# An attention and mixture-of-experts layer on eight cores: query blocks of 64, a third bank for scores, another order of the first pairs, no padding matmuls

## The chip, the cores and the metric

The kernel runs on all 8 cores of one Trainium2 chip, one program with other data on each core. The metric is the device time of the slowest core, in microseconds, as the median of runs. The engines are named as the profile names them: PE (matmul), PEld (its weight loads), DVE (vector), ACT (scalar), POOL (GpSimd), SP (the queue that issues most DMAs).

## The reference

For x of shape (4, 512, 128), 16 heads of width 8, float32:

```python
def attn(n):                               # n = layernorm(x), no gain
    q, k, v = n @ Wq + bq, n @ Wk + bk, n @ Wv + bv          # per head
    scores = q @ k.T / sqrt(8)
    scores = where(causal_mask, -1e9, scores)
    return concat(softmax(scores) @ v) @ Wo + bo
x = x + attn(layernorm(x))
h = sigmoid(layernorm(x) @ W_enc + b_enc) @ W_s2c + b_s2c    # 256, then 64 wide
gate = top2 of softmax(h @ Wr + br), scaled to sum 1         # 8 experts
e = sum_e gate_e * (relu(h @ W1[e] + b1[e]) @ W2[e] + b2[e])
x = x + layernorm(sigmoid(e @ W_c2s + b_c2s) @ W_dec + b_dec) * ln_g + ln_b
```

## The kernel before

Two cores share a sequence of 512 rows. Each core computes the keys and values of all 512 rows and the output of 256 of them, its own queries: two tiles of 128. Its rows are ordered own tile, other tile, own, other, so that for the causal mask the first query tile needs only the first 256 keys and the second needs all 512.

Every engine walks the same list of steps, made by `schedule()`, and does its part of each; semaphores order them. What is early in the list stands early in every engine's queue, and each queue is served in order. The steps are:

- `stats1`, `norm1`, `xT`: layer norm of x on DVE (line 894 writes `xn`), square roots on ACT, transposes on PE. POOL meanwhile fills constants: `masks()`, `shifted_units()`, then `selectors()` (the small tables `sel`, `number`, `gate` of the expert stage).
- `k`, `q`, `v`: projections. Keys and queries are split in three bf16 parts (`k_high`, `k_mid`, `k_low`). The parts are brought to the layout of the scores in two ways: for heads 0 to 5 by matmuls (`ksel`, `qsel`) whose result DVE or ACT copies out (lines 384 and 386); for heads 6 to 15 by DMAs (`stack()`, line 312): 9 for the keys, issued by SP and ACT, and 9 for the queries, issued by POOL. Behind its key DMAs SP issues the loads of `rows` and of `w_ffn` (lines 415 and 416). The first matmul of head 6, step `("max", 3, 0)`, waits until all 18 have landed.
- For each of 8 pairs of heads: `max` (three units; PE computes scores by query, DVE adds the mask and takes the row maximum, line 967), `split` (POOL cuts the maxima in two bf16 parts, lines 506 and 508), `negmax` (PE turns them, ACT copies them as extra rows of the queries, line 567), `score` (units X, X, Y: PE computes scores by key with the maximum subtracted, ACT takes the exponential, line 574, POOL zeroes what is masked, line 497), and `pv` (PE multiplies with the values, four heads side by side in `ps_v`, one step for each tile of keys).
- The list gives one pair's `max` two turns ahead of its `score` (table `ORDER`); the first pairs have an order of their own (`FIRST_PAIRS`). `PADS` puts matmuls of ones in front of some first maxima; `fill` steps are such matmuls elsewhere, `FILLS` says how many.
- `ctx_out` (ACT copies `ps_v`, line 577), `ctx_tok`, `ctxT`, `out_proj`, then the second norm and the experts. `ffn_setup` (matmuls into `ps_a`, two DVE operations at lines 955 and 957) prepares two biases.

PSUM has eight banks: three `ps_a` for maxima, two `ps_b` for scores, two `ps_v`, one `ps_m`. A score unit waits until the exponential of the unit that last used its bank is done. The four banks `ps_s` of `ksel` and `qsel` are the two `ps_b` and the two `ps_v`.

Of the kernel before, what the change touches and what calls it, by code (L numbers as in the profile page):

```python
# [21 lines left out]
A_BANKS, B_BANKS, V_BANKS, M_BANKS = 3, 2, 2, 1  # L22
# [8 lines left out]
HC = HID // P  # L31
GH = 4
# [11 lines left out]
END_ROWS = MAX_ROWS + 2  # L44
# [11 lines left out]
for _name, _n in (("wo", D), ("w_enc", HID), ("w_s2c", HC * 2 * M), ("w_dec", HC * D), ("wr", E), ("w1", E * EH // 2),  # L56
                  ("b1", E), ("w2", E * M), ("b2", E // 2), ("w_c2s", HID), ("b_enc", HC), ("b_c2s", HC),
                  ("b_s2c", 1), ("bv", 1)):
    FFN[_name] = (sum(n for _, n in FFN.values()), _n)
# [17 lines left out]
def key_tiles(g):  # L77
# [5 lines left out]
FILLS = (2, 14, 8, 0, 10, 2, 5)  # L83
# [5 lines left out]
FIRST_PAIRS = (("ksel", 0), ("ksel", 1), ("qsel", 0), ("qsel", 1), ("max", 0, 0), ("ksel", 2), ("max", 0, 1),  # L89
               ("qsel", 2), ("max", 0, 2), ("split", 0), ("ksel", 3), ("qsel", 3), ("max", 1, 0), ("ksel", 4),  # L90
               ("max", 1, 1), ("qsel", 4), ("negmax", 0), ("max", 1, 2), ("split", 1), ("ksel", 5),
               ("qsel", 5), ("score", 0, 0), ("score", 0, 1), ("score", 0, 2), ("negmax", 1), ("max", 2, 0), ("score", 1, 0), ("max", 2, 1), ("score", 1, 1),
               ("max", 2, 2), ("split", 2), ("score", 1, 2), ("max", 3, 0), ("max", 3, 1), ("negmax", 2), ("max", 3, 2),
               ("split", 3))
# [6 lines left out]


SETUP_AFTER = ("score", 5, 0)
# [5 lines left out]
def schedule():  # L109
# [4 lines left out]
    for turn in range(2, PAIRS + 2):  # L114
        for kind, part, ahead in ORDER:
# [3 lines left out]
            if kind == "pv":  # L119
# [22 lines left out]
def build(nc, a, out):  # L142
# [10 lines left out]
    with ExitStack() as ctx:  # L153
# [14 lines left out]
        ps_s = (ps_b[0], ps_b[1], ps_v[1], ps_v[0])  # L168
# [11 lines left out]
        number = sb("number", [P, TQ, E, 2])  # L180
        sel = sb("sel", [P, 2, M])
# [16 lines left out]
        w2 = column(w_ffn, FFN, "w2").rearrange("p (e m) -> p e m", e=E)  # L198


        x_all = sb("x_all", [P, KT, D])
        x_own = x_all[:, 0:KT:2, :]
# [50 lines left out]
        rows_in = sem("rows_in")  # L253
        ffn_in = sem("ffn_in")
# [5 lines left out]
        sel_set = sem("sel_set")  # L260
# [132 lines left out]
        def _(sp):  # L393
# [30 lines left out]
        def _(pool):  # L424
# [38 lines left out]
            def selectors():  # L463

                nc.gpsimd.memset(sel[:, :, :], 0.0).then_inc(sel_set, 1)
                nc.gpsimd.memset(gate[:, :, :, :], 0.0).then_inc(sel_set, 1)
                pool.wait_ge(sel_set, 2)
                for pair in range(E // 2):
                    for i in range(2):
                        strip = sel[STRIP * pair:STRIP * pair + STRIP, i, :]  # L470
# [659 lines left out]
```

## Time and profile before

| | |
|---|---|
| median of 3 runs (lowest to highest) | 71.76 us (71.46 to 71.81) |
| the profiled execution | 71.71 us |
| its span, slowest core (core 7) | 70.0 us |
| spans of the eight cores | 67.7 to 70.0 us |
| PE, DVE, ACT, POOL busy, core 7 | 57.8, 37.7, 40.2, 26.0 us |

A span is the time from the first to the last instruction of one core; the profiled execution's own time is 1.71 us above the largest. Busy times overlap. The trace holds all eight cores; core 7 is the slowest, and its mean granted PE clock is 0.970 of full.

### The profile page before, as it was taken

How to read it: one execution, taken by the hardware profiler on the slowest of the kernel's cores; microseconds unless marked ns; L12 is line 12 of the kernel's file. 1: busy time of each engine (PE TensorE's matmuls, PEld its weight loads, DVE VectorE, ACT ScalarE, POOL GpSimd, SP SyncE). 2: the span in 40 equal slices, each digit the busy share in tenths (PEclk: the TensorE clock that was granted, in tenths of full speed). 3: DMA queues.
4: the chain of work that ended last, by engine and by line, in shares of the span. 5: the costliest groups of instructions: out<-in, count | busy, mean ns of one | idle time of the engine just before them, and what ended most of it. 6: DMA issues, size and time to landing. Idle time of an engine off the chain costs nothing. (4 is left out here: it accounts for less than half of the span.)

```text
span 70.0 us, 1416 instructions; the slowest of 8 cores (67.7 to 70.0 us)
## 1 busy us (share of the span) xinstructions
PE 57.8 (83%) x471; PEld 34.6 (49%) x471; DVE 37.7 (54%) x141; ACT 40.2 (57%) x80; POOL 26.0 (37%) x90
## 2 busy tenths in 40 slices
PE   3983899979997686999999899969649979999600
PEld 2752679536563452435365435456437754464500
DVE  0089347859565498888675630330620098381460
ACT  2638258048558773698793997226994265603910
POOL 5999568991205243353855354300004000000000
PEclk9999757999999999999999999999999999999997
DMA  0795200455448810000000000000000000000002
GB/s 0 224 133 111 90 0 7 147 137 172 150 122 307 352 55 0 0 0 9 0 0 0 5 0 0 9 0 0 0 0 0 0 0 0 0 0 9 0 0 75
DMA packets 2707, 3.70 MB, mean 53 GB/s; under 512 B 492, under 2 KB 2276, under 8 KB 2548
## 3 DMA queue, kind: packets, MB, share of 16 engines
q1 hardware_dynamic: 1820, 2.94, 14.4%
q0 software_dynamic: 432, 0.37, 2.1%
q10 hardware_dynamic: 448, 0.30, 1.5%
q8 instruction: 4, 0.07, 0.3%
q14 instruction: 3, 0.02, 0.2%
HBM read 2.37 MB, written 0.13 MB: 36 GB/s over the span
## 5 line engine op out<-in xcount | busy, mean ns | idle before, releaser
L967 DVE CUSTOM_DVE_ANT_0 masked_scores<-ps_a,mask 128x512 bf16<-128x512 f32 (+1 forms) x32 | 16.8, 556 | 6.2 <-PE ps_a L627 5.9
L574 ACT ACTIVATE px<-ps_b 128x512 f32<-128x512 f32 x16 | 9.3, 596 | 4.7 <-PE ps_b L627 4.5
L627 PE MATMUL ps_v<-ones 128*128 128x256 bf16 x61 | 9.4, 309 | 1.1 <-DVE ones L903 1.1
L627 PE MATMUL ps_b<-qs,ks 102*128 102x256 bf16 (+1 forms) x64 | 9.1, 247 | 1.3 <-ACT qs L567 0.7
L627 PE MATMUL ps_a<-ks,qs 102*128 102x512 bf16 (+1 forms) x32 | 8.9, 329 | 0.4 <-DVE qs L386 0.4
L627 PEld LDWEIGHTS ps_v<-ones 128*128 128x128 bf16 x61 | 6.7, 111 | 2.6 <-DVE ones L903 1.1
L627 PEld LDWEIGHTS ps_b<-qs,ks 102*128 102x128 bf16 x64 | 4.8, 97 | 5.2 <-ACT qs L567 2.0
L529 ACT ACT_TABLE_LOAD x5 | 6.4, 1283 | 1.4 <-PEq L1103 1.3
L497 POOL TENSOR_SCALAR_AFFINE_SELECT px<-px 128x128 f32<-128x128 f32 x16 | 4.7, 292 | 6.5 <-ACT px L574 6.4
L312 POOL DMA_DIRECT2D qs<-q_parts x9 | 5.3, 597 | 0.2 <-issue 0.2
L574 ACT ACTIVATE py<-ps_b 128x512 f32<-128x512 f32 x8 | 4.8, 598 | 0.5 <-PE ps_b L627 0.3
L627 PE MATMUL ps_v<-px,vp 128*32 128x256 f32 x64 | 4.9, 390 | 0.0
L567 ACT CAST qs<-ps_m 4x512 bf16<-4x512 f32 x7 | 4.0, 578 | 1.2 <-PE ps_m L627 1.0
L506 POOL CAST mx_parts<-mx 128x4 bf16<-128x4 f32 x8 | 1.5, 189 | 8.5 <-DVE mx L967 8.5
L627 PEld LDWEIGHTS ps_a<-ks,qs 102*128 102x128 bf16 x32 | 2.7, 96 | 3.8 <-issue 3.1
L521 POOL TENSOR_TENSOR x_all<-x,rows 128x256 f32<-128x256 f32 x1 | 0.7, 722 | 8.0 <-ACT x L588 8.0
L497 POOL TENSOR_SCALAR_AFFINE_SELECT py<-py 128x256 f32<-128x256 f32 x8 | 3.3, 407 | 1.0 <-ACT py L574 1.0
L384 ACT CAST ks<-ps_b 96x512 bf16<-96x512 f32 x3 | 1.7, 582 | 3.0 <-PE ps_b L627 3.0
L630 PE MATMUL ps_a<-ident,xn 128*128 128x128 f32 x6 | 1.2, 287 | 2.7 <-DVE xn L894 2.7
L606 ACT ACTIVATE spikes<-ps_a,w_ffn 128x256 f32<-128x256 f32 x3 | 1.4, 474 | 3.4 <-PE ps_a L627 3.4
L627 PE MATMUL ps_v<-py,vp 128*32 128x128 f32 x64 | 3.2, 283 | 0.0
L627 PE MATMUL ps_a<-ones 128*128 128x256 bf16 x18 | 3.1, 274 | 0.0
(151 smaller groups left out, 104.2 us busy)
## 6 DMA issues: line engine op xcount, KB each, us to landing
w_ffn<-in_w_ffn SPq DMA_DIRECT2D x1, 1101.0 KB, 7.9
ks<-k_parts SPq DMA_DIRECT2D x7, 80.0 KB
qs<-q_parts POOLq DMA_DIRECT2D x9, 40.0 KB, 3.2
rows<-in_rows SPq DMA_DIRECT2D x1, 260.0 KB, 6.0
ks<-in_zeros SPq DMA_DIRECT2D x1, 240.0 KB
w_attn<-in_w_attn SPq DMA_DIRECT2D x1, 193.0 KB, 3.9
ks<-k_parts ACTq DMA_DIRECT2D x2, 80.0 KB
x_all<-in_x SPq DMA_DIRECT2D x1, 128.0 KB, 2.8
```

Of the source, the lines that this page charges most:

```text
L312: eng.dma_start(tile[first:first + GAP * (DK - 1) + 1:GAP, EARLY:, :], parts[0:LATE * DK, part, :]).then_inc(done, 16)
L384: o = copy(ks[0:ENDS, i, :], ps[0:ENDS, :])
L497: nc.gpsimd.affine_select(out=v, in_=v, compare_op=ALU.is_ge, fill=0.0, base=0, pattern=[[0, v.shape[1]], [1, P]], channel_multiplier=-1). ...
L506: nc.gpsimd.tensor_copy(mx_parts[:, pair, :, :, 0], v).then_inc(nm_split, 1)
L521: nc.gpsimd.tensor_tensor(x_own, x1[:, :, :], ln_b.unsqueeze(1).to_broadcast([P, TQ, D]), ALU.add).then_inc(x1_lnb, 1)
L529: nc.scalar.activation(unused[:, n:n + 1], eps[:, :], function)
L567: nc.scalar.copy(*max_rows(s[1], ps)).then_inc(freed(s), 1)
L574: nc.scalar.activation(dst, ps_b[m % B_BANKS][:, :], ACT.Exp, scale=QSCALE).then_inc(probs, 1)
L606: nc.scalar.activation(spikes[:, c, :], ps[:, 0:NQ], ACT.Tanh, bias=bias[:, c:c + 1], scale=0.5).then_inc(freed(s), 1)
L627: return nc.tensor.matmul(*args, start=start, stop=stop)
L630: return nc.tensor.transpose(dst, src, unit[0:src.shape[0], 0:src.shape[0]])
L967: o = nc.vector.tensor_tensor_reduce(out=masked_scores[:, h0 + n, c:c + w], in0=ps[:, w * n:w * n + w], in1=mask[:, c:c + w], scale=1.0, s ...
```

## The change

Queries are owned in blocks of 64: a core's rows are ordered own block, other block, four times, so each tile of 128 keys holds one own and one other block, and its own two tiles of queries are still 128 rows each. A tile of keys `kt` then needs only queries from column 64 `kt` on. Score units shrink from 512 columns to 448 (X) and 384 (Y), the products with the values from 256, 256, 128, 128 columns to 256, 192, 128, 64; the `max` units keep their sizes. The masks take six POOL operations instead of two, and now wait for the end of the first layer norm (`xn_ready`); the tables `sel` and `number` come with `w_ffn` from memory instead of being built. The own rows are loaded a second time, to a tile of their own. The banks become three `ps_b` and one `ps_v`, so that the second half of the heads can go into `ps_v` only after `ctx_out` of the first.

```diff
-A_BANKS, B_BANKS, V_BANKS, M_BANKS = 3, 2, 2, 1
+A_BANKS, B_BANKS, V_BANKS, M_BANKS = 3, 3, 1, 1
-FILLS = (2, 14, 8, 0, 10, 2, 5)
+FILLS = (2, 6, 0, 0, 10, 2, 5)
-PADS = {("max", 1, 0): 2, ("max", 1, 1): 4, ("max", 1, 2): 4, ("max", 2, 0): 2, ("max", 2, 1): 2, ("max", 2, 2): 2,
-        ("max", 3, 0): 2}
+PADS = {}
...
-                steps += {("pv", G // 2, 0): [("ctx_out", 0)], ("pv", G - 1, 0): [("ctx_tok", 0)]}.get(s, [])
+                steps += {("pv", G // 2 - 1, KT - 1): [("ctx_out", 0)], ("pv", G - 1, 0): [("ctx_tok", 0)]}.get(s, [])
...
-                if steps[-1] == SETUP_AFTER:
-                    steps.append(("ffn_setup",))
-    steps += [("ctx_out", 1), ("ctx_tok", 1)]
+    steps += [("ctx_out", 1), ("ctx_tok", 1), ("ffn_setup",)]
...
-        ps_s = (ps_b[0], ps_b[1], ps_v[1], ps_v[0])
+        ps_s = (ps_b[0], ps_b[1], ps_b[2], ps_v[0])
...
+            own = a["x"].rearrange("(t u two r) d -> u two r t d", u=2, two=2, r=BLOCK)
+            for u in range(2):
+                sp.dma_start(x_own[BLOCK * u:BLOCK * u + BLOCK, :, :], own[u, 0]).then_inc(x_own_in, 16)
             sp.dma_start(rows[:, :], a["rows"].partition_broadcast(P)).then_inc(rows_in, 16)
...
                 pool.wait_ge(mask_set, 2)
+                pool.wait_ge(xn_ready, KT)
...
-                    own = mask[:, S - NQ * t:S - NQ * t + P]
-                    nc.gpsimd.affine_select(out=own, in_=own, compare_op=ALU.is_ge, fill=MASKED, base=0,
-                                            pattern=[[-1, P]], channel_multiplier=1).then_inc(mask_set, 1)
+                    c = S - NQ * t
+                    for u in range(2):
+                        own = mask[BLOCK * u:BLOCK * u + BLOCK, c + P * u:c + P * u + BLOCK]
+                        pool.wait_ge(mask_set, 3 + 3 * t + u)
+                        nc.gpsimd.affine_select(out=own, in_=own, compare_op=ALU.is_ge, fill=MASKED, base=0,
+                                                pattern=[[-1, BLOCK]], channel_multiplier=1).then_inc(mask_set, 1)
+                    pool.wait_ge(mask_set, 5 + 3 * t)
+                    nc.gpsimd.memset(mask[0:BLOCK, c + P:c + NQ], MASKED).then_inc(mask_set, 1)
...
             shifted_units()
-            selectors()
...
-                    nc.scalar.activation(dst, ps_b[m % B_BANKS][:, :], ACT.Exp, scale=QSCALE).then_inc(probs, 1)
+                    if what == "X":
+                        dst, src = px[:, h, 0:7 * BLOCK], ps[:, 0:7 * BLOCK]
+                    else:
+                        dst = py[:, h:h + 2, 0:3 * BLOCK]
+                        src = ps[:, :].rearrange("p (h t) -> p h t", h=2)[:, :, 0:3 * BLOCK]
+                    nc.scalar.activation(dst, src, ACT.Exp, scale=QSCALE).then_inc(probs, 1)
...
-                    if g == 2 and i == 0:
-                        pe.wait_ge(s_freed[2], len(ring_s) // S_BANKS)
+                    if g == G // 2 and i == 0:
+                        pe.wait_ge(ctx_sb, 1)
...
-                if kind == "v":
-                    ps = full(dve, s)
+                if kind == "v_out":
+                    ps = full(dve, ("v",))
```

`FIRST_PAIRS` is also rewritten, with `v_out` (the copy of the values out of PSUM) as a step of its own. In PE's queue, from the fills behind the projections to the third unit of maxima, before (`ps_v<-ones` are fills, `k_parts,same` is `ksel`, `q_parts,shift` is `qsel`, `ps_a<-ks,qs` is `max`):

```order
L627 MATMUL ps_v<-ones 128x256 x14
L627 MATMUL ps_b<-k_parts,same 32x512 x6
L627 MATMUL ps_v<-q_parts,shift 96x256 x6
L627 MATMUL ps_a<-ks,qs 128x512
L627 MATMUL ps_b<-k_parts,same 32x512 x3
L627 MATMUL ps_a<-ks,qs 128x512
```

and in the same place of the changed kernel:

```order
L623 MATMUL ps_v<-ones 128x256 x6
L623 MATMUL ps_b<-k_parts,same 32x512 x6
L623 MATMUL ps_b<-q_parts,shift 96x256 x3
L623 MATMUL ps_v<-q_parts,shift 96x256 x3
L623 MATMUL ps_b<-k_parts,same 32x512 x3
L623 MATMUL ps_b<-q_parts,shift 96x256 x3
L623 MATMUL ps_a<-ks,qs 128x512
```

Eight fills are gone, and the stacks of head 2 stand ahead of the first maxima. On DVE the four copies of the values stood ahead of its first two stacks; in the changed kernel its queue reads, from the last part of the keys to the first maxima:

```order
L940 TENSOR_TENSOR k_parts<-k_rest,k_parts 128x256
L380 CAST ks<-ps_b 96x512
L382 CAST qs<-ps_b 96x256
L919 COPY vp<-ps_a 128x4x4x8 x4
L962 ISA masked_scores,mx<-ps_a,mask 128x512
```

The stacks now come first, and the copies fill the place between them and the maxima. At the end of attention PE's queue read, before (`ident,cu` is `ctx_tok`, `ident,ctok` is `ctxT`):

```order
L630 MATMUL ps_m<-ident,cu 128x128 x2
L627 MATMUL ps_v<-ones 128x256 x8
L630 MATMUL ps_a<-ident,ctok 128x128 x2
L627 MATMUL ps_m<-x_all,ident 128x256
L627 MATMUL ps_m<-w_ffn,cT 128x128 x2
```

and now, with the bank numbers shown:

```order
L626 MATMUL ps_m0<-ident,cu 128x128 x2
L623 MATMUL ps_a0<-ones,w_ffn 128x1 x2
L623 MATMUL ps_a0<-w_ffn,ones 128x128 x2
L626 MATMUL ps_a0<-ident,ctok 128x128 x2
L623 MATMUL ps_m0<-x_own,ident 128x256
```

The matmuls of `ffn_setup` take the place of eight fills there, in the same bank `ps_a0` that `ctxT` takes next.

## Rows read from the trace of the kernel before

**Rows 1.** The list of cores: span and mean granted clock.

```profile
core 1: 68.8 us, clock 0.998
...
core 5: 68.5 us, clock 1.000
...
core 7: 70.0 us, clock 0.970
```

**Rows 2.** Core 7, stretches of 1 us: length, PE busy, granted clock, DMA share, GB/s.

```profile
5.00:6.00 1.00, 0.05 (x1) 1.00 0.57 78
...
8.00:9.00 1.00, 1.00 (x4) 0.50 0.03 10
```

**Rows 3.** Core 1, timeline to 16 us (start, length, engine, operation, wait).

```profile
4.98 1.04 DVE L894 TENSOR_SCALAR xn<-x_all,mv,rs 128x128 f32<-128x128 f32 x2
...
7.77 0.37 ACT L543 COPY xT<-ps_a 128x256 f32<-128x256 f32 x1 [1.03 <-PE ps_a L630]
...
7.30 2.86 POOL L472 TENSOR_SCALAR_AFFINE_SELECT sel<-sel 32x64 f32<-32x64 f32 x8 [0.21 <-POOL gate L466]
...
10.76 5.31 POOL L312 DMA_DIRECT2D qs<-q_parts  x9 [0.21 <-issue]
...
11.07 0.42 DVE L945 TENSOR_TENSOR k_parts<-k_rest,k_parts 128x256 bf16<-128x256 f32 x1
...
14.30 0.69 DVE L967 CUSTOM_DVE_ANT_0 masked_scores<-ps_a,mask 128x512 bf16<-128x512 f32 x1 [0.67 <-PE ps_a L627]
```

**Rows 4.** Core 5, timeline of the same two steps.

```profile
4.84 0.60 DVE L894 TENSOR_SCALAR xn<-x_all,mv,rs 128x128 f32<-128x128 f32 x2
...
6.64 0.37 ACT L543 COPY xT<-ps_a 128x256 f32<-128x256 f32 x1
```

**Rows 5.** Core 5, query DMAs (line 312) and the load of w_ffn.

```profile
DMA to landing us min/median/max: 3.1/3.5/8.4
...
L416 SPq DMA_DIRECT2D w_ffn<-in_w_ffn x1: 426/426/426, 15.0 to 15.0; - x1
```

**Rows 6.** Core 1, timeline of PE, first pairs.

```profile
13.88 0.38 PE L627 MATMUL ps_a<-ks,qs 102*128 102x512 bf16 x1 [0.39 <-DVE qs L386]
...
20.75 0.40 PE L627 MATMUL ps_b<-qs,ks 102*128 102x128 bf16 x4 [0.47 <-ACT px L574]
...
23.77 0.39 PE L627 MATMUL ps_b<-qs,ks 102*128 102x128 bf16 x4
...
23.99 0.38 PE L627 MATMUL ps_a<-ones 128*128 128x256 bf16 x2
...
25.53 0.27 PE L627 MATMUL ps_m<-identb,mx_parts 128*4 128x128 bf16 x2 [0.72 <-POOL mx_parts L508]
...
26.47 0.39 PE L627 MATMUL ps_b<-qs,ks 102*128 102x256 bf16 x2
```

**Rows 7.** Core 1, timeline of PE, steady turns.

```profile
34.20 0.64 PE L627 MATMUL ps_v<-px,vp 128*32 128x256 f32 x8
...
35.22 0.50 PE L627 MATMUL ps_a<-ones,w_ffn 128*128 128x1 f32 x4
...
36.21 0.42 PE L627 MATMUL ps_v<-py,vp 128*32 128x128 f32 x8
...
38.47 0.39 PE L627 MATMUL ps_b<-qs,ks 102*128 102x256 bf16 x2 [0.19 <-ACT qs L567]
```

**Rows 8.** Core 1, timeline of ACT, one copy of turned maxima.

```profile
31.39 0.58 ACT L567 CAST qs<-ps_m 4x512 bf16<-4x512 f32 x1
```

**Rows 9.** Core 1, timeline of DVE, second setup operation.

```profile
36.45 0.28 DVE L957 SCALAR_TENSOR_TENSOR rows<-rows,ps_a 128x128 f32<-128x128 f32 x1
```

**Rows 10.** Core 1, timeline of PE, end of attention.

```profile
45.06 0.41 PE L630 MATMUL ps_m<-ident,cu 128*128 128x128 f32 x2 [0.58 <-ACT cu L577]
...
45.30 1.04 PE L627 MATMUL ps_v<-ones 128*128 128x256 bf16 x8
...
46.30 0.41 PE L630 MATMUL ps_a<-ident,ctok 128*128 128x128 f32 x2
```

More of the change, by code:

```diff
@@ L31 @@
 HC = HID // P
+BLOCK = P // 2
 GH = 4
@@ L198, in build @@
         w2 = column(w_ffn, FFN, "w2").rearrange("p (e m) -> p e m", e=E)
+        sel = column(w_ffn, FFN, "sel")
+        number = column(w_ffn, FFN, "number").rearrange("p (t e i) -> p t e i", t=TQ, i=2)
         x_all = sb("x_all", [P, KT, D])
-        x_own = x_all[:, 0:KT:2, :]
+        x_own = sb("x_own", [P, TQ, D])[:, :, :]
         st1 = sb("st1", [P, KT, 6])
@@ L747, in _ @@
                         for kt in range(2):
-                            last = unit(ps[:, NQ * kt:NQ * kt + NQ], h, slice(P * kt, P * kt + P), slice(0, NQ))
+                            last = unit(ps[:, NQ * kt:NQ * kt + NQ - BLOCK * kt], h, slice(P * kt, P * kt + P),
+                                        slice(BLOCK * kt, NQ))
                     else:
                         for n in range(2):
-                            for i in range(2):
-                                kt, c = 2 + i, NQ * n + P * i
-                                last = unit(ps[:, c:c + P], h + n, slice(P * kt, P * kt + P), slice(P, NQ))
+                            for kt in range(2, KT):
+                                c = NQ * n + P * (kt - 2)
+                                last = unit(ps[:, c:c + NQ - BLOCK * kt], h + n, slice(P * kt, P * kt + P),
+                                            slice(BLOCK * kt, NQ))
                     last.then_inc(scores, 1)
@@ L1092 @@
     rows = np.concatenate([f["bo"], f["b_dec"], f["ln_g"], f["ln_b"], f["br"]])
+    sel = np.zeros((P, 2, M), np.float32)
+    for e in range(E):
+        sel[STRIP * (e // 2) + e, e % 2] = 0.5
+    sel = sel.reshape(P, 2 * M)
     w_ffn = np.concatenate([
@@ L1097 @@
         f["b_enc"].reshape(HC, P).T, f["b_c2s"].reshape(HC, P).T,
-        np.concatenate([f["b_s2c"], f["b_s2c"]]).reshape(-1, 1), f["bv"].reshape(-1, 1)], axis=1)
+        np.concatenate([f["b_s2c"], f["b_s2c"]]).reshape(-1, 1), f["bv"].reshape(-1, 1), sel,
+        np.tile(np.repeat(np.arange(E, dtype=np.float32), 2), (P, TQ))], axis=1)
     q_rows = np.zeros((END_ROWS, NQ), np.float32)
-    q_rows[MAX_ROWS, 0:P] = q_rows[MAX_ROWS + 1, P:NQ] = 1.0
+    for i in range(KT):
+        q_rows[MAX_ROWS + i, BLOCK * i:BLOCK * i + BLOCK] = 1.0
     x = f["embeddings"]
@@ L1105 @@
     for core in range(CORES):
-        order = TILE_ORDER[core % 2]
-        tiles = x[core // 2].reshape(KT, P, D)
+        own, other = OWN[core % 2], OWN[1 - core % 2]
+        blocks = x[core // 2].reshape(2 * KT, BLOCK, D)
         k_rows = np.zeros((END_ROWS, 2, S), np.float32)
@@ L1111 @@
             k_rows[M_PARTS * head:M_PARTS * head + M_PARTS, head] = -1.0
-        if order[1] > order[0]:
-            k_rows[MAX_ROWS, :, P:2 * P] = MASKED
-        if order[3] > order[2]:
-            k_rows[MAX_ROWS + 1, :, 3 * P:4 * P] = MASKED
-        maps.append({"x": np.concatenate([tiles[t] for t in order]), "w_attn": w_attn, "rows": rows, "w_ffn": w_ffn,
+        for i in range(KT):
+            if other[i] > own[i]:
+                k_rows[MAX_ROWS + i, :, P * i + BLOCK:P * i + P] = MASKED
+        maps.append({"x": np.concatenate([blocks[b] for pair in zip(own, other) for b in pair]), "w_attn": w_attn, "rows": rows, "w_ffn": w_ffn,
                      "zeros": np.zeros((1, LATE * S // 2), np.float32),
@@ L1125 @@
     for core in range(CORES):
-        for i in range(TQ):
-            t = TILE_ORDER[core % 2][2 * i]
-            y[core // 2, P * t:P * t + P] = results[core]["out"][P * i:P * i + P]
+        for i in range(KT):
+            b = OWN[core % 2][i]
+            y[core // 2, BLOCK * b:BLOCK * b + BLOCK] = results[core]["out"][BLOCK * i:BLOCK * i + BLOCK]
     return y
```

74 lines of the change are left out of this document (29 added, 45 removed).

## The prediction, as made before the changed kernel ran

> **What bounds the kernel now.** I read the list of cores first, since the metric is the slowest one. Core 7 takes 70.0 us and core 1 68.8 us, at mean clocks of 0.970 and 0.998 [rows 1]. The stretches of 1 us say where core 7 lost it: from 8 to 9 us PE is busy throughout at half the clock, 1.2 GHz, in the projections; from 5 to 6 us, between the first fills and the first transposes, it was busy for only 0.05 [rows 2]. On core 1 the grant holds. So 1.2 us of the metric is a drop of the clock that not all cores have, and I work out the rest on core 1. The profiled execution's 71.71 us is 1.71 above its largest span, and 0.05 under the median of 71.76, so spans are turned to times by adding 1.7.
>
> The timelines of core 1 then show four stages.
>
> Up to the first maxima (14.30 on DVE) it is one chain. In it the two halves of the norm take 1.04 us for two operations on core 1 [rows 3], but 0.60 on core 5 [rows 4]: the same operations, against a POOL that fills constants at the same time. The copy of the last transposes on ACT starts at 7.77 on core 1 and at 6.64 on core 5 [rows 3, 4]; the norm itself began 0.14 earlier there (4.84 against 4.98).
>
> From the first maxima to the scores of pair 2 (26.47 on PE) PE either works or waits for a turned maximum or a free score bank: three waits, the first 0.47 and the last 0.72 [rows 6], 1.74 in all with the 0.55 between them. Between them stand 18 pads.
>
> From 26.47 to 38.47 PE has no idle time but the last 0.19 [rows 6, 7]: it is the bound. These 12.00 us are four turns and one setup of 0.99 (35.22 to 36.21) [rows 7], so 2.75 a turn. At 38.47 it waits 0.19 for ACT's copied maximum, so ACT's chain from score to exponential to copy is just behind PE.
>
> After that come the last products and a serial tail in which fills only cover waits [rows 10].
>
> **The change part by part, on core 1.**
>
> *The norm without POOL beside it.* POOL now waits for its end. By core 5 the copy of `xT` starts 7.77 - 6.64 - 0.14 = 0.99 earlier [rows 3, 4]. ACT has a table load that ends close to the new time, so there is no more to have. Bounds: 0 (something else is late) to 1.0; core 5 is the same chain, so I take 0.99.
>
> *What POOL does later.* It needs six chained mask operations at the 0.36 us of the eight in the profile (2.86 us) [rows 3], then 1.5 for the shifted units: from 6.35 to 10.1 or 10.3. The maxima of pair 0 need the masks (8.6), the first stack needs the shifted units, and the keys' third part, which ended at 11.49 [rows 3], comes at 10.5: covered by 0.2 to 0.4. Its DMAs then start at 10.2 instead of 10.76 and hold POOL 5.31 us [rows 3], to 15.6.
>
> *Eight fills and the four value copies.* Fills cost 0.12 us each [rows 10]; before, they held the first stack up after the keys were ready. Now it starts at 10.55, DVE casts at once, and the value copies (0.88) run while PE waits for the casts. Following PE, ACT and DVE through the new order, the first maxima start on PE at 12.55, and on DVE at 12.97 instead of 14.30 [rows 3]: 1.33 earlier, 0.34 of it from this part. DVE is then busy up to that very time, so the copies sit on the edge: later by 0.2 if the casts slip.
>
> *First maxima to scores of pair 2.* On PE this took 26.47 - 13.88 = 12.59 [rows 6]. I take out the three waits (1.74), 18 pads, which are as wide as fills, at 0.11 (2.0), and the stacks of head 2, moved ahead: three matmuls of 256 columns at 0.12 and about as much for the keys' three, 0.7 [rows 10]. That leaves 8.15 of work, 7.85 with the smaller score units. Then I put new waits in, by following the semaphores: the first turned maxima behind POOL's DMA issue (split possible at 15.6, PE wants it at 15.3 and gets it at 16.1: 0.75), the Y unit of pair 0, whose third bank is still the stack of head 5 (0.25), the copy of the second turned maxima (0.95), the split of pair 2 (0.7): 2.65. So 10.5 instead of 12.59: 2.1 gained. Bounds: if pads only covered waits, the waits grow by their 2.0 and the gain is 0.1 or so; with only the old waits it is 3.0. I take 2.1, because the old order had the first score of each pair two units further ahead of the next split.
>
> *Steady turns.* The score units lose 64, 64 and 128 columns per pair. Four matmuls of 128 columns take 0.22 us (23.77 to 23.99) [rows 6], so 256 columns are worth 0.11. The products go from 0.64 us at 256 columns to 0.42 at 128 [rows 7]: 0.21 per 128, so 64 fewer in every second step is 0.10 per pair. Lower bound for both 0, if a matmul of 64 columns costs what one of 128 does. On ACT 256 columns cost 0.58 - 0.37 = 0.21 [rows 3, 8], so its turn shrinks by 0.21 as well, but the chain from one pair's second score to the next pair's first, just behind PE already [rows 7], loses only 0.08 and binds in every second turn. I take 0.17 per turn, 4 turns: 0.7. `ffn_setup` leaves: 0.99 [rows 7], of which I keep 0.87, as some of it covered the wait of 0.19. DVE, with maxima of unchanged size, is 0.3 late at first. Sum 1.25; bounds 0.6 to 1.6.
>
> A rule speaks against the column gain. The Trainium skill, page "TensorE: Matmul & The Clock Gate", section "Back-to-back issue gap", gives about 81 ns per matmul for a stream of load and matmul at 128 columns. The rows have 55 ns (0.22 for four) [rows 6]. By the page's figure a 64-column matmul would be bound by its load and the Y units would gain nothing; the sum would be 0.2 smaller. I go by the rows.
>
> *One bank for the products.* The second half of the heads waits for ACT's copy of the first: 0.58 of PE idle where such a copy stands bare [rows 10]. One score unit (0.2) lies between, and ACT is in the middle of an exponential: about 0.3 lost in PE's order, given back by the smaller units up to the last product. Net 0.07 gained; bounds -0.4 to 0.3.
>
> *The tail.* The setup's matmuls (0.99) take the place of 8 fills (1.00) [rows 7, 10]. But `ctxT` takes the same bank, so it must now wait for DVE's two setup operations, the second of which ended 1.51 after the first setup matmul began (36.73 less 35.22) [rows 7, 9]: on core 1's clock 45.30 + 1.51 and 0.1 of signal, 46.9 instead of 46.30 [rows 10]. This loses 0.6, all on the chain. Bounds 0.3 to 0.7.
>
> Sum on core 1: 0.99 + 0.34 + 2.1 + 1.25 + 0.07 - 0.6 = 4.15, so 64.65 us of span.
>
> *The clock.* The first transposes now begin about 0.6 earlier, so the idle stretch ahead of core 7's drop [rows 2] is much shorter. I expect no core to lose 1.2 us there, and the slowest core to be like core 1 with some 0.2 of spread: 64.65 + 0.2 + 1.7 = **66.5 us**. Its own range is 65.4 (waits of the first pairs as before) to 67.7 (a core still has the drop).
>
> **Rivals.**
>
> *The clock drops after the first maxima.* Without pads PE idles for some 2.6 us of ten, in pieces of up to 0.95. For it: core 7's drop came after a stretch in which PE stood almost idle [rows 2]. Against: in the old kernel waits of 0.47 to 0.72 us in this stage left the clock at full on core 1 [rows 1, 6]. Core 7's drop cost 1.2 us [rows 1]; in a stage where PE sets the pace, I take 1.2 to 1.7. Time 67.9. The Trainium skill has the rule on the same page, section "What's actually happening": throttled is the default, activity releases it. By that rule pads are what one keeps, and this rival is the outcome. Chance 0.16.
>
> *The DMAs of the late heads become the wait.* Core 5 was 1.1 us ahead of core 1 at the copy of `xT`, but ended only 0.3 ahead [rows 1, 3, 4]: its slowest query DMA took 8.4 us to land, where the median took 3.5, with `w_ffn` issued at 15.0, when POOL still had one to issue [rows 5]. Head 6 is now wanted at about 20.5. The last query DMA issues at 15.0 and `w_ffn` behind two more loads at about 16: at the median it lands by 18.5. If `w_ffn` overtakes it, it lands at 23.4, and 2.5 of that is not covered: 69.0. Chance 0.10.
>
> *The pads were free.* The second stage gains nothing, since their time was waiting anyway: 66.5 + 2.1 = 68.6. Chance 0.08.
>
> *Slower.* The grant falls at the first maxima and stays low into the steady turns, where PE has no idle time and each us at 1.2 GHz costs half a us. The 5.2 us between forecast and now are used up when some 12 us are spent so, from 13 to 25 us: then 72.5. No core shows such a stretch. Chance 0.04.
>
> The forecast has the rest, 0.62. The range of 65.2 to 68.6 leaves out the slower case, most of the DMA case and half of the free pads: under 2 in 10. A measurement of this kernel tells about 0.5% from no change. All cases but the last lie below 71.4: faster 0.94, same 0.02, slower 0.04.
>
> **What would show it.** DVE: the four operations of the norm at 0.34 each (0.60 for two), first maxima at 13.0. PE: score of pair 2 at 23.0, turns of 2.6, a stall of 0.3 ahead of the products of the second half, `ctxT` waiting for DVE's setup by 0.6. ACT: exponentials at 0.54 and 0.49 instead of 0.60. POOL: last DMA issued by 15.1. The forecast is wrong if the granted clock is at half on any core after 13 us, if PE waits ahead of head 6 for a DMA, or if a turn still takes 2.75.

## The result: 68.0 us instead of 71.8

| | before | after |
|---|---|---|
| time, median of 4 | 71.78 us (71.46 to 73.44) | 68.00 us (67.88 to 71.92) |
| profiled execution | 71.71 us | 67.88 us |
| largest and smallest span of a core | 70.0 and 67.7 us | 66.2 and 64.9 us |

The ratio of the times is 0.948, with an interval of 0.944 to 0.953: 5.2% faster. The forecast was 66.5 us with a range of 65.2 to 68.6. So its sign and its range held, and it was 1.4 to 1.5 us too low. The ratios and verdicts in this document compare executions without a long drop of the clock; how often such drops come, and why that belongs to this change, is told with the experiments.

The list of cores comes first again (span, mean granted clock):

```profile
core 0: 65.0 us, clock 1.000
...
core 2: 66.2 us, clock 0.955
```

Core 0 keeps the clock at full and needs 65.0 us, where the forecast gave 64.65. The slowest core, core 2, has a mean clock of 0.955 and needs 66.2. With the 1.7 us between span and time that makes 67.9. So two things are missing from the forecast: 0.35 us in the work that every core does, and 1.2 us on the slowest core, of which it had 0.2.

The second is seen in the stretches of 2 us (length, PE busy, granted clock, DMA share, GB/s). First core 2, then core 0:

```profile
20.00:22.00 2.00, 1.16 (x11) 1.00 0.84 180
22.00:24.00 2.00, 1.74 (x8) 0.68 0.98 323
24.00:26.00 2.00, 2.00 (x13) 0.50 0.30 122
```

```profile
20.00:22.00 2.00, 1.07 (x11) 1.00 0.90 242
22.00:24.00 2.00, 1.91 (x17) 1.00 0.80 262
```

Both cores have done the same, and PE was about as idle on both from 20 to 22 us. After it the granted clock of core 2 is at 1.2 GHz until about 26 us, while core 0 goes on at 2.4 GHz. The price can be read on PE's timeline, here two rows of core 2, the third turned maxima and the first score of pair 3:

```profile
22.26 0.27 PE L623 MATMUL ps_m<-identb,mx_parts 128*4 128x128 bf16 x2 [1.02 <-POOL mx_parts L498]
...
27.40 0.36 PE L623 MATMUL ps_b<-qs,ks 104*128 104x256 bf16 x2
```

That is 5.14 us. Core 0 takes 4.19 for it (22.09 to 26.28), so the drop costs 0.95 there.

The timeline of PE on core 0 (start, length, engine, operation, wait) answers to [rows 6, 7, 10]. Since the cores differ by some tenths in when their input lands, stages are compared, not times of day:

```profile
12.84 0.38 PE L623 MATMUL ps_a<-ks,qs 104*128 104x512 bf16 x1
...
19.91 0.36 PE L623 MATMUL ps_b<-qs,ks 104*128 104x256 bf16 x2 [0.69 <-ACT qs L558]
...
20.74 0.33 PE L623 MATMUL ps_b<-qs,ks 104*128 104x128 bf16 x4
22.09 0.27 PE L623 MATMUL ps_m<-identb,mx_parts 128*4 128x128 bf16 x2 [1.02 <-POOL mx_parts L498]
...
23.03 0.37 PE L623 MATMUL ps_b<-qs,ks 104*128 104x256 bf16 x2
...
33.98 0.37 PE L623 MATMUL ps_b<-qs,ks 104*128 104x256 bf16 x2 [0.29 <-ACT qs L558]
34.75 0.64 PE L623 MATMUL ps_v<-px,vp 128*32 128x256 f32 x8 [0.41 <-ACT cu L573]
...
40.65 0.41 PE L626 MATMUL ps_m<-ident,cu 128*128 128x128 f32 x2 [0.58 <-ACT cu L573]
...
40.90 0.50 PE L623 MATMUL ps_a<-ones,w_ffn 128*128 128x1 f32 x4
...
42.51 0.41 PE L626 MATMUL ps_a<-ident,ctok 128*128 128x128 f32 x2 [0.56 <-DVE rows L952]
```

- First maxima to first score of pair 2: 12.84 to 23.03 are 10.19 us. Before, it was 12.59 [rows 6].
- Four steady turns: 23.03 to 33.98 are 10.95. Before, 12.00 [rows 7].
- From there to the transposes of the second half: 6.67 (33.98 to 40.65). Before, 6.59 [rows 7, 10]. The wait of 0.41 for ACT's copy of the first half is the one bank for the products.
- From these transposes to `ctxT`: 1.86, with 0.56 of waiting for DVE's second setup operation. Before, 1.24 [rows 10].

And the front of core 0, on DVE, ACT and POOL, which answers to [rows 3, 4]:

```profile
4.90 0.60 DVE L889 TENSOR_SCALAR xn<-x_all,mv,rs 128x128 f32<-128x128 f32 x2
...
6.64 0.37 ACT L534 COPY xT<-ps_a 128x256 f32<-128x256 f32 x1
...
9.91 0.71 POOL L455 COPY shift<-identb 128x144 bf16<-128x144 bf16 x1
10.43 5.31 POOL L308 DMA_DIRECT2D qs<-q_parts  x9
...
10.16 0.60 DVE L940 TENSOR_TENSOR k_parts<-k_rest,k_parts 128x256 bf16<-128x256 f32 x1
...
13.26 0.69 DVE L962 CUSTOM_DVE_ANT_0 masked_scores<-ps_a,mask 128x512 bf16<-128x512 f32 x1
```

The norm takes 0.60 for two operations, `xT` is copied at 6.64 as on core 5 before, and the first maxima come at 13.26 on DVE instead of 14.30 [rows 3]. But DVE's subtraction for the keys' third part takes 0.60 instead of 0.42 [rows 3]. It runs beside the shifted units that POOL now makes at that time, and POOL's copy takes 0.71, where it took 0.52 on core 1 before.

### The profile page after: what moved, and what is told of

Its sections match the earlier page's. It is cut to its first block and busy times, and to the rows that moved or that the text cites. A ratio compares the mean times of both kernels' runs of the same rounds, so it can differ in the third digit from the quotient of the medians.

```text
span 66.2 us, 1333 instructions; the slowest of 8 cores (64.9 to 66.2 us)
## 1 busy us (share of the span) xinstructions
PE 53.3 (81%) x437; PEld 30.8 (47%) x437; DVE 36.4 (55%) x141; ACT 37.9 (57%) x80; POOL 24.1 (36%) x77
## 5 line engine op out<-in xcount | busy, mean ns | idle before, releaser
L570 ACT ACTIVATE px<-ps_b 128x448 f32<-128x448 f32 x16 | 8.4, 544 | 5.6 <-PE ps_b L623 5.5
L623 PE MATMUL ps_a<-ks,qs 104*128 104x512 bf16 (+1 forms) x32 | 9.6, 355 | 0.0
L623 PE MATMUL ps_b<-qs,ks 104*128 104x256 bf16 (+1 forms) x64 | 8.6, 242 | 1.1 <-ACT qs L558 1.0
L623 PEld LDWEIGHTS ps_b<-qs,ks 104*128 104x128 bf16 x64 | 4.8, 99 | 4.7 <-ACT qs L558 1.9
L488 POOL TENSOR_SCALAR_AFFINE_SELECT px<-px 64x128 f32<-64x128 f32 x16 | 4.6, 287 | 5.1 <-ACT px L570 4.6
L623 PE MATMUL ps_v<-px,vp 128*32 128x256 f32 (+1 forms) x64 | 4.9, 394 | 0.4 <-ACT cu L573 0.4
L623 PEld LDWEIGHTS ps_a<-ks,qs 104*128 104x128 bf16 x32 | 2.7, 99 | 3.9 <-issue 2.9
L570 ACT ACTIVATE py<-ps_b 128x384 f32<-128x384 f32 x8 | 3.9, 493 | 0.5 <-PE ps_b L623 0.4
L488 POOL TENSOR_SCALAR_AFFINE_SELECT py<-py 64x256 f32<-64x256 f32 x8 | 3.3, 409 | 0.7 <-ACT py L570 0.5
L623 PE MATMUL ps_v<-py,vp 128*32 128x128 f32 (+1 forms) x64 | 2.9, 258 | 0.0
```

Source lines behind the costliest of these rows:

```text
L488: nc.gpsimd.affine_select(out=v, in_=v, compare_op=ALU.is_ge, fill=0.0, base=0, pattern=[[0, v.shape[1]], [1, BLOCK]], channel_multiplier= ...
L570: nc.scalar.activation(dst, src, ACT.Exp, scale=QSCALE).then_inc(probs, 1)
L623: return nc.tensor.matmul(*args, start=start, stop=stop)
```

## The experiments

Four questions: is the drop at 22 us made by the removal of the matmuls of ones (pads), what did those cost, is the tail's loss the bank, and what did the front's wait, the third bank and the narrower blocks each bring?

**The changed kernel again**, beside the next three runs.

> The changed kernel as it is, to have its ratio to the kernel before on the same chip as the runs beside it, and more executions in which to see on which cores the clock drops. Ratio 0.948 (0.944 to 0.953 before). Theory of the clock (the shortfall of 1.4 us against the forecast is a drop of PE's granted clock to half at 22 to 26 us, on some cores only, and the slowest core is one of them): one to three cores show a drop in that stretch and spans of 65.8 to 66.3, the others keep the clock there and end at 64.7 to 65.4. Rival (the shortfall lies in the work of every core): the spans of all cores lie within 0.4 us of each other.

Six executions: 67.78, 68.92, 71.52, 71.71, 72.93 and 73.36 us. In the shortest the spans run from 65.0 to 66.0 us, and the three cores at 65.8 to 66.0 have mean clocks of 0.957 to 0.974. In the four longest most cores end at 64.7 to 65.5 as ever, and one to three end at 69.8 to 71.6 us with mean clocks of 0.866 to 0.899. The profiled one (68.92) has a core at 67.2 whose grant is 0.50 from 22 to 28 us. The theory's drops are there, and they can be five times as dear as in the first profile. The kernel before also has executions with a longer core, but of its 17 on this chip one was above 72.2 (73.19), and on two other chips none of 9 and three of 11 (73.45 to 73.72). So not every long drop belongs to the change.

**Pads back where they were.**

```diff
-PADS = {}
+PADS = {("max", 1, 0): 2, ("max", 1, 1): 4, ("max", 1, 2): 4, ("max", 2, 0): 2, ("max", 2, 1): 2, ("max", 2, 2): 2,
+        ("max", 3, 0): 2}
```

> The 18 matmuls of ones are put back ahead of the maxima, where the kernel before had them; all else is the changed kernel. Theory (they were partly on PE's path, and they also held the clock): those ahead of the first turned maxima (6, 0.66 us) lie in PE's wait for POOL and cost nothing, those of the later maxima push the chain of maxima, splits and copies on by 0.6 to 1.3, so a core that keeps its clock ends at 65.6 to 66.3 instead of 65.0; no core drops at 22 to 26 us; time 67.4 to 68.2, ratio 0.940 to 0.950, so about the same as without them. Rival one (the pads were free, the removal gained nothing): such a core ends at 65.0 still, and without the drop the time is 66.9, ratio 0.932. Rival two (the pads cost their whole 2.0 us and the clock drops anyway): 70.0, ratio 0.975.

67.89 us (67.71 to 68.18 in six executions), ratio 0.952 (0.945 to 0.958). No core is below full clock from 12 to 56 us. PE on core 7, third turned maxima and first score of pair 2:

```profile
22.75 0.27 PE L624 MATMUL ps_m<-identb,mx_parts 128*4 128x128 bf16 x2 [0.79 <-POOL mx_parts L499]
...
23.69 0.37 PE L624 MATMUL ps_b<-qs,ks 104*128 104x256 bf16 x2
```

The wait ahead of the third turned maxima is 0.79 instead of 1.02. The stage from the first maxima (12.84 there too) to the score of pair 2 is 10.85 instead of 10.19. So 0.66 of the pads' 2.0 us lie on the path, as the theory had it, and cores end at 65.5 to 66.1. The rival "the pads were free" falls, and so does the one in which the clock drops all the same. In the metric the removal gained nothing: 67.89 us with the pads, and 67.78 to 68.02 in the four shortest executions without them. What a core at full clock gains, the slowest one loses again.

**Pads in the waits.**

```diff
+WAIT_PADS = {("negmax", 0): 5, ("score", 1, 0): 5, ("negmax", 2): 8, ("negmax", 3): 3}
...
                     ps = take(pe, s)
+                    for _ in range(WAIT_PADS.get(s, 0)):
+                        mm(ps[:, 0:2 * P], busy[:, 0:P], busy)
                     pe.wait_ge(nm_split, 2 * pair + 2)
```

The same two lines stand ahead of the scores' wait for the turned maxima, where the wait for a free bank now comes first.

> 21 matmuls of ones (256 columns, 0.11 us each) are put into PE's four waits of this stage: 5 ahead of the first turned maxima, 5 ahead of the first score of pair 1, 8 ahead of the third turned maxima, 3 ahead of the fourth. Theory (PE standing idle in these waits is what the drop follows): no core drops at 22 to 26 us; a core that kept its clock before ends where it did (65.0, up to 0.3 more where a pad outlasts the wait), the slowest core comes down from 66.2 to 65.4, and the time from 67.9 to 67.1, ratio 0.936. Rival (the drop comes from something else, as the start of the products or the transfers that run then): the same one to three cores still drop, 67.9 to 68.2, ratio 0.948 to 0.951.

67.24 us (67.04 to 67.81 in six), ratio 0.944 (0.937 to 0.951). Spans in the profiled execution are 64.9 to 65.3. Core 2 in the stretches where the changed kernel's dropped, then three rows of PE on core 0:

```profile
20.00:22.00 2.00, 1.95 (x21) 1.00 1.01 319
22.00:24.00 2.00, 2.00 (x18) 1.00 0.45 178
```

```profile
20.92 1.04 PE L624 MATMUL ps_m<-ones 128*128 128x256 bf16 x8
22.02 0.27 PE L624 MATMUL ps_m<-identb,mx_parts 128*4 128x128 bf16 x2
...
23.05 0.35 PE L624 MATMUL ps_b<-qs,ks 104*128 104x256 bf16 x2
```

Eight pads fill the 1.02 us, the turned maxima follow at 22.02 where they came at 22.09, and the score of pair 2 comes at 23.05 where it came at 23.03. PE is busy nearly throughout and the grant stays at 2.4 GHz, on all eight cores of the profile from 2 to 56 us. The rival (another cause) falls: only the idle time is gone. One core in an execution that was not profiled has a mean clock of 0.960 and a span of 65.7, so a short drop may still occur.

**Another bank for the setup.**

```diff
         "xT", "k", "q", "v", "max", "ffn_setup")])}
+    ring_a[("ffn_setup",)] += 1
```

> The setup of the later biases goes to the next bank of its ring, so the transposes of the context no longer use the bank that DVE reads for the setup. Theory (the wait ahead of these transposes, 0.56 us behind DVE's second setup operation, is one for the bank alone): they start at 41.95 instead of 42.51 on a core with full clock, right behind the setup's matmuls and DVE's last context product (ends 41.74), and the end moves by 0.5: ratio 0.941. Rival (the time comes back further on, as DVE's setup operations then hold up DVE's statistics, or PE has its projection wait for ACT anyway): the transposes start earlier but the end moves by less than 0.2, ratio 0.946 or more.

`ctxT` on core 3, which kept its clock:

```profile
40.56 0.41 PE L627 MATMUL ps_m<-ident,cu 128*128 128x128 f32 x2 [0.58 <-ACT cu L574]
...
41.80 0.41 PE L627 MATMUL ps_a<-ident,ctok 128*128 128x128 f32 x2
```

It starts 1.24 after the transposes of the second half, as it did before [rows 10], and the cores that keep their clock end at 64.1 to 64.7 instead of 64.7 to 65.4. So the 0.6 reaches the end. The times (66.92 the lowest, ratio 0.941 with 0.931 to 0.950) are spread by the clock: 7 of 13 executions were at 71.0 or more. One of them was profiled. Its core 5 with a span of 70.6:

```profile
20.00:22.00 2.00, 0.98 (x12) 0.86 0.94 221
22.00:24.00 2.00, 2.00 (x12) 0.50 0.69 260
...
34.00:38.00 4.00, 4.00 (x30) 0.50 0.02 4
38.00:42.00 4.00, 3.30 (x38) 0.94 0.01 2
```

The drop begins in the same stretch, behind the same idle time, and the stretches left out here are at 0.50 too: some 16 us at half, for some 6 us of span. This is the mechanism of the forecast's "Slower" rival.

**Both together.**

> The matmuls of ones in PE's waits and the setup's own bank, together. Theory: both gains add (0.6 us of tail, seen on the cores without a drop in the run of the bank alone, where spans were 64.1 to 64.6; and no drop at 22 us): spans 64.3 to 64.9 on all cores, 66.6 us, ratio 0.928 (0.922 to 0.935), no core above 65.2. Rival (the bank changes the tail so that the clock falls there): a core or more above 65.5, 67.2 or more.

66.45 us (66.33 to 66.49 in five), ratio 0.927 (0.924 to 0.930), spans of 64.2 to 64.8 in all five. The gains add, and the spread is 0.16 us where that of the bank alone was 6.

The next three are run on the kernel with pads in its waits (67.24), so that the clock does not blur them.

**The columns of before.**

```diff
-                            last = unit(ps[:, NQ * kt:NQ * kt + NQ - BLOCK * kt], h, slice(P * kt, P * kt + P),
-                                        slice(BLOCK * kt, NQ))
+                            last = unit(ps[:, NQ * kt:NQ * kt + NQ], h, slice(P * kt, P * kt + P), slice(0, NQ))
...
-                        dst, src = px[:, h, 0:7 * BLOCK], ps[:, 0:7 * BLOCK]
+                        dst, src = px[:, h, :], ps[:, :]
```

The Y units and the products change likewise. This kernel leaves out the right pairing of queries and keys in the second tiles: only the size of the work is that of before.

> On the kernel with matmuls of ones in the waits, scores, exponentials and products get the columns of the kernel before back (the second tiles' columns are then computed for other queries than they stand for; only the work's size counts). Theory (matmuls with fewer columns are cheaper, and PE sets the pace in the steady turns): these go from about 2.57 to 2.75 us, the stage before them grows by 0.3, spans go from 65.0 to 66.0 to 66.4, the time from 67.2 to 68.3 to 68.7, ratio 0.952 to 0.958. Rival (a matmul of 64 columns costs what one of 128 does, and in the rest ACT or the maxima bind): 0.4 or less in all, below 67.7.

68.56 us, ratio 0.957 (0.953 to 0.960); 1.3 us dearer. Four steady turns take 11.58 (23.00 to 34.58) instead of 10.95, so the columns are worth 0.16 a turn. The forecast took 0.17. Two rows of PE's products at the old widths, 256 and 128 columns:

```profile
25.50 0.64 PE L623 MATMUL ps_v<-px,vp 128*32 128x256 f32 x8
...
28.25 0.42 PE L623 MATMUL ps_v<-py,vp 128*32 128x128 f32 x8
```

At the new widths of 192 and 64 the profile of after has 0.53 and 0.32 in place of 0.64 and 0.42. A matmul of 64 columns is thus cheaper here than one of 128. The score units show the same in bf16: the product behind a Y unit comes 0.26 us after it with two matmuls of 128 columns and two of 64 (30.56 to 30.82, core 0 after), and 0.31 after it with four of 128 (33.89 to 34.20, core 1 before). The Trainium skill's figure that stood against this ("TensorE: Matmul & The Clock Gate", section "Back-to-back issue gap", about 81 ns per matmul at 128 columns) does not agree with these rows: four such matmuls took 0.22 us [rows 6], 55 ns each.

**Two banks and two.**

```diff
-A_BANKS, B_BANKS, V_BANKS, M_BANKS = 3, 3, 1, 1
+A_BANKS, B_BANKS, V_BANKS, M_BANKS = 3, 2, 2, 1
...
-                    if g == G // 2 and i == 0:
-                        pe.wait_ge(ctx_sb, 1)
+                    if g == 2 and i == 0:
+                        pe.wait_ge(s_freed[2], len(ring_s) // S_BANKS)
```

> The banks of the kernel before, two for scores and two for products, on the kernel with matmuls of ones in the waits. Theory (the third bank was worth the waits of the first pairs alone): from the first maxima to the first score of pair 2 PE takes 0.3 to 0.6 more, as a unit waits for an exponential to free its bank; the wait of 0.41 us for the copied context of the first half goes, and the steady turns stay: 67.2 to 67.6, ratio 0.937 to 0.942. Rival (the third bank carries the steady turns): PE waits for a free bank in every turn, 0.2 to 0.4 each, and the time is 68.3 or more.

67.03 us (66.76 to 67.26), ratio 0.934 (0.930 to 0.937). The first score of pair 0 to that of pair 2 takes 5.71 on core 3 against 5.53, so 0.18 more, and the turns are the same. The products of the second half follow their score with no wait (0.28 after it, where it was 0.77):

```profile
34.15 0.35 PE L624 MATMUL ps_b<-qs,ks 104*128 104x256 bf16 x2 [0.39 <-ACT qs L559]
34.43 0.64 PE L624 MATMUL ps_v<-px,vp 128*32 128x256 f32 x8
```

So in the changed kernel the third bank brings 0.18 and costs 0.4 to 0.5, 0.2 net against it. The 0.2 is read from the rows; the ratios of the two runs (0.934 and 0.944) touch at 0.937. Of the 2.40 us by which the stage of the first pairs is shorter, 0.18 is this bank.

**No wait for the norm.**

```diff
                 pool.wait_ge(mask_set, 2)
-                pool.wait_ge(xn_ready, KT)
```

> POOL no longer waits for the end of the norm before it makes the masks, on the kernel with matmuls of ones in the waits. Theory (POOL beside it slows the norm): two operations of the norm take 0.9 to 1.05 us instead of 0.60, the copy of the last transposes starts 0.5 to 1.0 later, DVE's subtractions of the keys' third part get back from 0.60 to 0.42, and the first maxima come 0.4 to 0.8 later, with the end: 67.6 to 68.0, ratio 0.943 to 0.948. Rival (POOL's later masks and DMAs took back what the norm gained): first maxima within 0.2 and the time within 0.3 of the kernel with the wait, 67.0 to 67.5.

67.08 us (66.95 to 67.28), ratio 0.935 (0.932 to 0.939). The theory falls. The time is within the rival's bounds, but for another reason than it gave, since the norm did not slow down, and the first maxima moved by more than its 0.2. DVE on core 7, then POOL at that time:

```profile
4.78 0.60 DVE L893 TENSOR_SCALAR xn<-x_all,mv,rs 128x128 f32<-128x128 f32 x2
...
9.83 0.42 DVE L944 TENSOR_TENSOR k_parts<-k_rest,k_parts 128x256 bf16<-128x256 f32 x1
...
12.74 0.69 DVE L966 CUSTOM_DVE_ANT_0 masked_scores<-ps_a,mask 128x512 bf16<-128x512 f32 x1
```

```profile
4.97 0.63 POOL L443 TENSOR_SCALAR_AFFINE_SELECT mask<-mask 64x64 bf16<-64x64 bf16 x2
...
6.81 0.59 POOL L450 MEMSET shift<- 128x600 bf16 x1
```

The norm takes 0.60 with POOL at work beside it, and 0.60 to 0.66 on all eight cores. In the kernel before, POOL did this on core 1 while the norm took 1.04 from 4.98 on [rows 3] and 1.12 for its second half:

```profile
4.79 0.54 POOL L440 TENSOR_SCALAR_AFFINE_SELECT mask<-mask 128x128 bf16<-128x128 bf16 x2
5.28 0.60 POOL L445 MEMSET shift<- 128x600 bf16 x1
5.94 0.34 POOL L448 COPY same<-identb 128x192 bf16<-128x192 bf16 x1
```

Six of eight cores then had a slow norm. What stood beside it were a select on 128 partitions, a memset of 600 columns and copies; beside selects on 64 partitions the norm is at its 0.60. (On core 5, the exception [rows 4], the same memset stood beside it and took 0.69 instead of 0.60 itself: either side can be the one that gives way.) Whether the kind of operation decides, or its length and which engine starts first, no run tells: none changes one of them alone. The masks of blocks of 64, which are chained and take longer, push memset and copies behind the norm by themselves. The wait adds nothing, and it moves the copies to DVE's subtractions: with it the third key part took 0.60 (core 0 after) and 0.59 (core 7 with pads in the waits), without it 0.42, and on core 7 the first maxima come 0.32 sooner after the same start (12.74 with statistics at 3.40, 13.08 at 3.42 with the wait). In the time this is at most 0.2 (67.08 against 67.24), and the intervals of the two ratios overlap.

**Half of the pads, and the kernel before without any.** First the pads of the third turned maxima alone, then those of the first two waits alone.

> The changed kernel with 8 matmuls of ones ahead of the third turned maxima only (the wait of 1.02 us up to 22 us). Theory (this last long wait tips it): no core drops at 22 us, 67.1 to 67.4, ratio 0.937 to 0.941. Rival (the idle time at 18 to 20 us is enough, or the sum of all waits): some cores still drop from 20 to 22 us on, and the time is 67.8 or, where a core stays at 1.2 GHz for long, 70 to 73.

> The changed kernel with 5 matmuls of ones ahead of the first turned maxima and 5 ahead of the first score of pair 1 (waits of 0.66 and 0.69 us), and none in the wait of 1.02 us. Theory (the wait of 1.02 us tips it): cores drop as in the changed kernel, 67.8 to 68.0 or more, some executions with a core at 69 to 71 us of span. Rival (idle time up to 20 us is what counts, or the sum over the stage): no core drops, 67.1 to 67.4, ratio 0.937 to 0.941.

67.32 and 67.41 us (medians), ratios 0.936 (0.933 to 0.939) and 0.938 (0.936 to 0.941). In both profiles every core keeps its clock from 12 to 56 us. In eight executions of nine either half was enough: one, with the third wait's pads alone, had a core at 69.4 us (71.14), and it is not the one profiled. The profiled execution with the first waits' pads took 68.38: core 6 had the early drop and a span of 66.6.

```profile
8.00:10.00 2.00, 2.00 (x6) 0.50 0.09 23
```

So the theory of both runs (the wait of 1.02 us tips it) is not borne out: without pads in it the clock held as well. Core 2 of that run, with the wait open:

```profile
20.00:22.00 2.00, 0.98 (x12) 1.00 0.94 324
```

It stood as idle there as any core that dropped. The other side, that the idle time of the whole stage counts, fits both runs: from 14 to 22 us PE was busy for 5.5 to 6.2 of the 8 us on the cores of the changed kernel and of that with the other bank, and for 6.4 us or more here. But the next run has a core that drops after 6.7, so a sum over the stage does not tell the cores apart either.

> The kernel before, without its 18 matmuls of ones ahead of the maxima, and nothing else. Theory (they cost time on PE's path, as I counted them at up to 2.0 us, and held the clock): a core that keeps its clock takes 11.0 to 11.9 us from the first maxima to the first score of pair 2 instead of 12.6, its span falls from 68.8 to 67.5 to 68.1, but some cores drop after 20 us and the slowest ends at 69 or later: 70.0 to 72, no clear gain. Rival one (the pads were covered by waits in this order): that stage keeps its 12.4 to 12.6 us. Rival two (no core drops, as the waits in this order are 0.7 us at most): 69.3 to 70.0.

72.74 us (71.91 to 73.06), above the median of 71.75 of the kernel before in each of five executions. I have no interval for it, three of the eleven executions of before were longer still (73.45 to 73.72), and my range was 70.0 to 72. No gain is all that it shows. On core 0, which keeps its clock, the first pairs take 11.32 us (13.88 to 25.20) instead of 12.59, and its span is 67.5: the pads cost 1.27 in that order. But core 5 drops like this,

```profile
20.00:22.00 2.00, 1.24 (x9) 1.00 1.01 302
22.00:24.00 2.00, 1.69 (x10) 0.56 0.44 176
```

and stays at half until about 32 us, and on core 7 PE waits for something new:

```profile
25.32 1.01 PE L626 MATMUL ps_a<-ks,qs 102*128 102x512 bf16 x2 [2.73 <-DMA qs<-q_parts]
```

2.73 us for a query DMA of the late heads, on core 1 2.15. This is the rival of the forecast that the changed kernel did not show. In this kernel the faster core reaches head 6 before that DMA has landed.

**A version that beats both.** All edits that paid, with two pads instead of five ahead of the first score of pair 1 (its wait is shorter), and one more: in the first pairs the second turned maxima go ahead of the Y unit of pair 0, so that ACT copies them before that unit's exponential.

```diff
-               ("score", 0, 0), ("score", 0, 1), ("max", 2, 0), ("score", 0, 2), ("negmax", 1), ("max", 2, 1),
+               ("score", 0, 0), ("score", 0, 1), ("max", 2, 0), ("negmax", 1), ("score", 0, 2), ("max", 2, 1),
```

> A version meant to beat both: matmuls of ones in PE's waits, the setup's own bank, POOL's masks without the wait for the norm, the banks of the kernel before (two and two), and the second turned maxima ahead of the Y unit of pair 0, so that ACT copies them before that unit's exponential. Theory: against the 66.45 us of the first two edits 0.3 for the keys' split undisturbed, 0.2 for the banks, and 0.3 to 0.4 for the first score of pair 1, which comes 2.0 us after that of pair 0 instead of 2.41, with all that follows: 65.6, ratio 0.915 (0.910 to 0.922). Rival to the last edit (DVE's maxima, nearly gapless up to 20 us, set the split of pair 2, not the score of pair 1): the first score of pair 2 comes within 0.1 of where it did, and the time is 65.9 to 66.1. What would upset all: clock drops, as the waits' pads were counted for other waits.

65.32 us (65.15 to 65.47 in six), ratio 0.910 (0.908 to 0.911).

```profile
core 0: 63.7 us, clock 0.981
...
core 3: 63.0 us, clock 0.990
```

```profile
16.80 0.55 PE L624 MATMUL ps_b<-qs,ks 104*128 104x256 bf16 x4
...
18.83 0.36 PE L624 MATMUL ps_b<-qs,ks 104*128 104x256 bf16 x2
...
22.01 0.35 PE L624 MATMUL ps_b<-qs,ks 104*128 104x256 bf16 x2
```

The first score of pair 1 comes 2.03 after that of pair 0 (2.41 with pads alone), and that of pair 2 comes 5.21 after it (5.71 in the run with two banks). The rival to the last edit (DVE sets the pace) falls. How much of these 0.4 to 0.5 reaches the end no run isolates: the banks, the norm's wait and this edit together gave 1.1 us against the 66.45 of the first two, where I had expected 0.8 to 0.9.

## Why the prediction was right in sign and 1.4 us too low

Point by point, on the core that keeps its clock (core 0 after against core 1 before):

| step | forecast | measured |
|---|---|---|
| norm without POOL beside it | 0.99 | 1.05 (7.77 to 6.64, less 0.08 of earlier start) |
| rest of the front, to PE's first maxima | 0.34 | about 0 (13.88 to 12.84 in all) |
| first maxima to scores of pair 2 | 2.1 | 2.40 |
| steady turns | 1.25 | 1.05 |
| one bank for the products | 0.07 | -0.08 |
| tail | -0.6 | -0.62 |
| sum | 4.15 | 3.8 |
| drop of the clock, slowest core | none; 0.2 of spread | 1.2 |

*The norm.* The size was right, in part by luck. That POOL's memset and copies made the norm slow fits the rows, but the wait is not what took them away: without it the norm takes 0.60 as well, since the longer chain of masks moves them behind it.

*The rest of the front.* This is the term that missed most on an undisturbed core. I let POOL's later work be covered because the maxima need it only later. I did not ask what it would run beside: DVE's subtractions for the key and query parts take 0.56 and 0.60 instead of 0.42, 0.32 more together, and these are on the chain: without the wait the first maxima came 0.32 sooner.

*First pairs.* The sum of removed work and new waits held to 0.3. The waits forecast at 0.75, 0.25, 0.95 and 0.7 were 0.66, about 0.25, 0.69 and 1.02: their sum was right, single ones were off by up to 0.3. So the 0.3 lies in the work between, 7.57 us where the forecast had 7.85. Pads are worth 0.66 in the new order and 1.27 in the old one, so of the 2.4 between half and three quarters is the order and the smaller units, the stacks of head 2 that now stand ahead of this stage among it. The third bank has 0.18 of it.

*Steady turns.* The columns gave 0.16 a turn as forecast. The shortfall of 0.2 fits PE's waits on core 0: 0.41 ahead of the fourth turned maxima at 24.89 us, and 0.29 at 33.98 behind ACT's copy, where it had been 0.19 [rows 7].

*Tail.* As forecast, and the bank experiment shows the cause.

*The clock.* The step that failed is "the slowest core to be like core 1 with some 0.2 of spread". The early drop is gone from the profile as I said: no core of it is below full clock from 4 to 12 us. It can still come, as one core of the run with the first waits' pads shows. Nor did the DMA rival come: from 18 to 30 us PE waits for no DMA on any of the eight cores. But the clock now falls on some cores at 20 to 24 us, by the rival to which I gave 0.16. I argued against it with a core that had kept its clock through single waits of 0.47 to 0.72. That core had 18 pads between its waits: from 14 to 22 us its PE was busy for 7.43 us, and core 2's after the change for 6.09. I looked at single waits and not at the idle time of the stage. The stretch from 20 to 22 us alone does not show it: core 2 of the kernel before was busy there for 1.14 us, as little as core 2 after the change (1.16), and kept its clock. The Trainium skill's rule, "TensorE: Matmul & The Clock Gate", section "What's actually happening" (throttled is the default and activity releases it), agrees with what these traces show: with pads in the waits core 2's PE was busy for 1.95 of these 2 us, and the clock stayed.

My price of the rival (67.9) met the first runs, in part by luck. It had 1.2 to 1.7 us for the drop, where the slowest core ended 1.0 beyond the forecast's spread, and the other 0.35 is the work that every core does. And its tail was missing: in 12 of 23 executions of the two kernels that have no pads in the new order a core ended above 68 us. In 35 executions of the seven kernels with all the old pads, or pads in all the waits, none did. On one chip, side by side, it was 11 of 19 against none of 12. The executions without a long drop differ in the same way: in each of the 23 some core has a mean clock of 0.974 or less, and in the 35 one core has (0.960). I gave "slower" 0.04 because "no core shows such a stretch". The profile of before could not show it, since it had the pads. (The sum for that rival was loose as well: at half a us for each us at 1.2 GHz, 5.2 us are used up after 10.4 us; 12 us make the 72.5.)

Open: why one core drops and its neighbour with the same idle time does not, and how long a drop lasts (3, 7 or 16 us here). In particular, cores 2 and 3 of the first profile were busy for 6.09 and 6.12 us from 14 to 22 us, and only core 2 dropped. That the executions that weren't profiled are of this kind is read from their spans and clocks alone.

## What to carry to other kernels

Before you take out work that only keeps an engine busy, price it twice: what of it lies on the path (here 0.66 of 2.0 us), and what the clock does on the worst core in many executions, not on one core in one. Put such work into the waits: here 21 pads left the spans at 64.9 to 65.3, and no core had a long drop in 29 executions with pads there. When an operation or a bank is moved, ask in the new place what was asked in the old: what runs beside it, and who wants the bank next.

## What the runs showed of the hardware that I had not expected

- The granted clock falls after a stretch of half-idle PE on some cores only and stays at 1.2 GHz for 3 to 16 us, although PE is busy throughout meanwhile (busy 4.00 of 4.00 us at 0.50). One of about 3 us cost 0.95 us, the longest some 6.
- POOL's work beside DVE slows one of the two, and not always the same: two norm operations took 1.04 to 1.12 us beside a memset and copies, and 0.60 to 0.66 beside selects on 64 partitions; on another core the norm kept its 0.60 and the memset took 0.69 instead of 0.60. Kind, length and order were not varied apart. DVE's subtraction took 0.60 instead of 0.42, and POOL's own copy 0.61 instead of 0.34, when they ran together.
- Eight products (float32, 32 wide) of 64 columns take 0.32 us, 128 columns 0.42, 192 columns 0.53, 256 columns 0.64: 0.1 per 64 columns down to the smallest.
